# Expert shares stored four times in DRAM, each quarter of the partitions spread from its own copy

### Which function is being tuned?

```python
def _moe(tokens, router_w, w1, b1, w2, b2):
    logits = tokens @ router_w.T
    probs = softmax(logits, axis=-1)
    rw, re = top_k(probs, 2)
    rw = rw / maximum(rw.sum(-1, keepdims=True), 1e-12)
    combine = zeros((N, E)).at[arange(N)[:, None], re].set(rw)
    out = tokens
    for e in range(E):                                   # E = 8 experts, D = 64
        h = gelu(tokens @ w1[e] + b1[e], approximate=False)
        out = out + combine[:, e:e + 1] * (h @ w2[e] + b2[e])
    return out
...
t = t + _moe(_ln_t(t), ...)                              # tokens are pixels, 56 x 56 x 32
```

### What does the change do?

There are four copies of the stored shares. A store has four DMAs instead of two, for each image and each half of the experts one, whose source names each of its four rows four times. A spread still has two DMAs per half of the units, but the source of each names four copies, 16 partitions from each. The counts of the semaphore `stored` follow.

```diff
+COPIES = 4
...
-    rows_dram = nc.dram_tensor("rows", [2, 2, UNITS * CHUNK], F32).ap()
+    rows_dram = nc.dram_tensor("rows", [2, COPIES, 2, UNITS * CHUNK], F32).ap()
...
-            after(act, stored, 32 * (c - 1))
+            after(act, stored, 64 * (c - 1))
...
                 for b in range(2):
                     first = 64 + EXPERTS * b
-                    sp.dma_start(rows_dram[slot].rearrange("o (e b n) -> e o b n", b=2, n=CHUNK)[:, :, b, :],
-                                 exact[first:first + EXPERTS, slot, :]).then_inc(stored, 16)
+                    for odd in range(2):
+                        sp.dma_start(rows_dram[slot, :, odd, :].rearrange("r (e b n) -> e r b n", b=2, n=CHUNK)[:, :, b, :],
+                                     exact[first + odd:first + odd + 7:2, slot, :].unsqueeze(1)
+                                     .broadcast_to([4, COPIES, CHUNK])).then_inc(stored, 16)
...
-                sp.wait_ge(stored, 32 * (c + 1))
+                sp.wait_ge(stored, 64 * (c + 1))
                 for odd in range(2):
                     sp.dma_start(weights[slot][64 * odd:64 * odd + 64, 4 * half:4 * half + 4, :]
                                  .rearrange("p u n -> p (u n)"),
-                                 rows_dram[slot, odd, 4 * half * CHUNK:(4 * half + 4) * CHUNK].partition_broadcast(64)
+                                 rows_dram[slot, :, odd, 4 * half * CHUNK:(4 * half + 4) * CHUNK].unsqueeze(1)
+                                 .broadcast_to([COPIES, 64 // COPIES, 4 * CHUNK])
                                  ).then_inc(weights_ready[slot][half], 16)
```

### What did one profiled run look like?

One profiled execution on the slowest core, in us unless ns is written; L12 is line 12 of the kernel. 1 busy time (PEld: TensorE's weight loads), 2 busy tenths in 40 slices (PEclk: granted clock), 3 DMA queues, 4 the chain that ended last, 5 costly groups with the idle time before them and its releaser, 6 DMA issues.

```text
span 314.8 us, 4723 instructions; the slowest of 8 cores (300.6 to 314.8 us)
## 1 busy us (share of the span) xinstructions
PE 261.8 (83%) x1380; PEld 174.0 (55%) x1380; DVE 197.5 (63%) x478; ACT 171.6 (54%) x388; POOL 114.0 (36%) x228
## 2 busy tenths in 40 slices
PE   4595798689899889796997899699699979987956
PEld 4594768454576456363554575456357646553422
DVE  0655955993557634564894868569395766966533
ACT  1637845365712657374565467467446756756521
POOL 5007830850110443442544334325334434444000
PEclk9978659657955767797999599789969979999978
DMA  6997000000000004659757593775849659668690
GB/s 155 284 338 240 0 1 2 1 0 2 0 2 0 2 0 111 132 109 220 160 118 153 117 229 91 154 177 123 196 107 199 160 117 215 169 146 208 157 226 29
DMA packets 12368, 38.15 MB, mean 121 GB/s; under 512 B 2916, under 2 KB 7876, under 8 KB 12104
## 3 DMA queue, kind: packets, MB, share of 16 engines
q1 hardware_dynamic: 12344, 37.86, 50.0%
HBM read 34.20 MB, written 3.65 MB: 120 GB/s over the span
## 4 chain that ended last, share of the span: by engine, by line
DMA 26%; PE 25%; issue 12%; POOL 10%; DVE 9%; ACT 9%; SPq 7%; DVEq 0%; POOLq 0%
DMA prob<-rows 13%; DMA early<-rows 7%; PE ps L1249 5%; PE ps L1271 3%; DMA rows<-exact 3%; DVE prob L1420 3%; POOL rstd L1437 3%; DMA prob<-in_b 3%; SPq L1527 2%; DVE negmax L1082 2%; PE ps L528 2%; POOL uts L1444 2%; POOL early L1155 2%; PE ps L1196 2%; ACT ps L1327 2%
## 5 line engine op out<-in xcount | busy, mean ns | idle before, releaser
L1327 ACT ACTIVATE ps<-ps,b 128x448 f32<-128x448 f32 x112 | 64.9, 606 | 29.8 <-PE ps L1249 28.8
L1249 PE MATMUL ps<-us,w1h 128*128 128x448 f32 x112 | 52.7, 470 | 22.7 <-DVE prob L1420 22.6
L1271 PE MATMUL ps<-prob,w 128*64 128x448 f32 x224 | 57.1, 607 | 2.0 <-DVE prob L1420 2.0
L1249 PEld LDWEIGHTS ps<-us,w1h 128*128 128x128 f32 x112 | 23.6, 210 | 53.5 <-issue 50.9
L1420 DVE TENSOR_TENSOR prob<-ps,prob 128x448 f32<-128x448 f32 x56 | 33.2, 617 | 31.5 <-DMA prob<-rows 25.5
L1249 PE MATMUL ps<-us,w1l 128*128 128x448 f32 x112 | 45.0, 402 | 0.0
L1420 DVE TENSOR_TENSOR prob<-ps,early 128x448 f32<-128x448 f32 x56 | 32.8, 616 | 14.8 <-DMA early<-rows 9.2
L1444 POOL TENSOR_TENSOR uts<-sq,uts 112x512 fp32r<-112x512 f32 x14 | 18.0, 1284 | 23.0 <-ACT uts L1300 23.0
L890 ACT ACTIVATE prob<-ps 119x512 f32<-119x512 f32 (+1 forms) x32 | 17.6, 596 | 15.2 <-PE ps L535 15.0
L1271 PEld LDWEIGHTS ps<-prob,w 128*64 128x64 f32 x224 | 13.9, 145 | 21.4 <-issue 11.9
L1249 PEld LDWEIGHTS ps<-us,w1l 128*128 128x128 f32 x112 | 24.2, 216 | 0.8
(11 more groups left out here) (134 smaller groups left out, 479.5 us busy)
## 6 DMA issues: line engine op xcount, KB each, us to landing
early<-rows SPq DMA_DIRECT2D x28, 448.0 KB, 7.5
prob<-rows SPq DMA_DIRECT2D x28, 448.0 KB, 7.5
xp<-in_x SPq DMA_DIRECT2D x14, 224.0 KB, 8.1
out_x<-xp SPq DMA_DIRECT2D x14, 224.0 KB, 2.0
prob<-in_k_resize SPq DMA_DIRECT2D x1, 1792.0 KB, 12.6
poolm<-in_k_pool SPq DMA_DIRECT2D x1, 1015.0 KB, 10.0
den<-parts_rows SPq DMA_DIRECT2D x4, 128.0 KB, 10.0
rows<-exact SPq DMA_DIRECT2D x28, 14.0 KB
```

Of the source, the lines that this page charges most:

```text
L1249: i = pe.matmul(bank(P_Z[u % 4], 128, CHUNK), w[:, 128 * e:128 * e + 128], us[:, c % RING, b, :], start=(w is w1h), stop=(w is w1l))
L1271: pe.matmul(ps[C * b:C * b + C, P_Y, 0:CHUNK], w2[:, e, :], hidc[:, u % HIDC, :], start=False, stop=(e == EPAIRS - 1), skip_group_check=Tr ...
L1327: act.activation(z, z, ACT.Gelu, bias=b1[:, u // 2:u // 2 + 1]).then_inc(hid_ready, 1)
```

### How fast was the old version?

| what | value |
|---|---|
| time, median of 2 runs | 315.4 us (314.38 to 316.43) |
| the profiled execution's own time | 316.57 us |
| its span on the slowest core | 314.8 us |
| TensorE, VectorE, ScalarE, GpSimd busy | 83%, 63%, 54%, 36% |
| the loading queue's packets, share of 16 engines | 50.0% |
| share of the chain that ended last: spread into `prob`, spread into `early`, store | 13%, 7%, 3% |
| first and last issue of a spread | 119.6 us, 297.6 us |
| two issues of the store from 203.57 us on | 1.32 us |

### What was expected?

The prediction took the spread's transfer, carried by four engines at 80 GB/s, to bound the kernel: 119.6 us to the first spread + 14 chunks x 23 us + 12 us = 454 us; it predicted 450 us, range 360 to 595.

### Faster or slower?

New time over old: 1.574, so slower.

The changed kernel takes 497.87 us (median of 11 runs, 490.47 to 501.07) against 314.81 us (median of 10 runs) for the kernel before: the ratio is 1.574, with a 95% interval of 1.563 to 1.585. The ratios here compare the fast runs of both kernels, because some executions of any of them come out longer by some per cent, so they differ a little from the quotient of the medians. The profiled execution has a span of 494.4 us on its slowest core, 179.6 us more than the 314.8 us of the kernel before.

What follows compares the result with a forecast made beforehand.

Steps and rivals of the forecast that it cites:

- the sum: Whole kernel: first spread at 119.6 us, 14 chunks of 23 us, 12 us after the last transfer, making 454 us.
- the gap: Between one chunk's spread and the next: no time was forecast, 14 chunks of 23 us simply followed each other.
- the larger store: Store of the shares: four issues instead of two, about 1.3 us added a chunk, on some eight passes of the chain.
- The engine count: Spread: its source begins with four copies, so four engines carry it instead of 16, as in the four-row store.
- The rate of one engine: Spread: each of the four engines gives about 20 GB/s, together 80 GB/s, 23 us a chunk against about 13.
- The ends of the range: Spread at 13.9 GB/s an engine: 33 us a chunk, end near 594 us; at twice that, 17 us and 365.
- The rival: Spread keeps 16 engines; copies give 2 us against 1.3 lost, some eight passes; chances: faster 0.08, within 2% 0.09.

### Why was the prediction right?

The forecast was that four engines, in place of 16, would carry the spread, because its source now begins with four copies, and that the kernel would be slower: 450 us, range 360 to 595. The kernel took 497.87 us, so the direction, the mechanism and the range held, and the cause is shown. What the sum missed is the gap between two transfers and the larger store. With the spread's source beginning with 2, 4, 8 and 16, the share of the DMA engines in it was 0.12, 0.25, 0.52 and 1.01, and the times were 737, 498, 429 and 337 us. The last of these keeps the four copies and only puts 16 repeats ahead of them, and so takes 161 of the 183 us back. In a spread of these four, 2, 4, 8 and 16 packets were under way at once for most of the time (98%, 94%, 82% and 74% of a stretch of 5 to 12 us).

- **The engine count, read from the store of the kernel before.** There a transfer whose pattern begins with four rows showed at most two tenths of the engines. That was thin evidence, two short bursts of 0.1 to 0.2, but it pointed to the right mechanism. The Trainium skill, "DMA: Bandwidth & Descriptors", section "Why a DMA increments its semaphore by 16 and not by 1", says that the engines used are the largest number up to 16 that divides the outermost size of both patterns; the four shares above agree.
- **The rate of one engine, put at 20 GB/s.** It measured 22 GB/s (88 / 16 / 0.25, 342 to 354 us) to 25 GB/s. The guess that an engine does better with fewer beside it held for four, and not for eight (14.5 GB/s).
- **The sum, which was 41 us short** (454 against the span of 494.4). It took 23 us a chunk, as if one transfer followed the other without a gap, a first spread at 119.6 us and 12 us at the end. Measured from one spread's first issue to the next: 28.3 us for the first five steps (124.88 to 266.27 us) and 24.5 us for the other eight (to 462.52 us), 26.0 us on average. So the 3.0 us a step that were missing make 39 of the 41 us. The start, at 124.9 us, makes 5.3, of which 3.7 lie ahead of the first store and so ahead of the change. The last chunk with the end, 31.9 us instead of 35, takes 3 back. The 3.0 us are the difference of two misses that by luck partly cancelled: at the 88 to 103 GB/s measured, the 1.835 MB of a chunk take 18 to 21 us and not 23, so 4 to 7 us of the later steps of 24.5 us go beyond the spread's own bytes, where the sum had nothing.
- **The gap, a term put at nothing.** The store for the next chunk is issued while a spread is in flight and lands only behind it: from the store's first issue to the spread's it took 4.2 to 4.4 us in the first two chunks, where no spread was in flight, and about 6.6 us in most later ones. The next spread, which waits for that store, was issued at 316.47 us, 1.0 us after the spread in flight had landed, and the DMA engines stood at a share of 0.10 from 315.5 to 318.5 us. In the first step SyncE also waited 21.9 us for a 16 KB store of the attention (8.3 before). The same section of that page of the Trainium skill says that a transfer on fewer than 16 engines takes the lowest-numbered ones, which would put store and spread on the same four; the profile doesn't number the engines, but the waits fit.
- **The ends of the range.** They were worked out with the rate that one engine had before, 13.9 GB/s, and with twice that. The first gives 594 us, as stated; the second gives 363 us, or 370 with a chunk rounded to 17 us, and not 365, which changes nothing.
- **The larger store, put at 1.3 us a chunk on about eight passes.** With the store of four copies kept and the spread put back, the kernel took 339.52 us: 24 us more than before. From store to spread it was 61.3 us instead of 41.7 in the 14 chunks together, 1.4 us a chunk, of which the added issues are 1.3. So the price of the issues was right, but it returns in every chunk: the term, some 10 us, was less than half of the 24. The sum of 454 us left it out altogether; its 23 us a chunk are the bytes alone.
- **The rival, that all 16 engines stay and the copies give up to 2 us a spread.** With the source written as 16 repeats first and the four copies inside, all 16 engines carried the spread, and the kernel took 337 us. The transfer was no faster than from one copy (229 against 231 GB/s), and the time 3 us below the 339.52 us with one copy, which is too little to tell from noise. So with all engines kept four copies are slower too, by 22 us, because the larger store is still paid.

By the medians, 22 to 24 of the 183 us belong to the store of four copies and 158 to 161 to the spread on four engines.

### What carries over to other kernels?

Read the DMA share in a transfer's own window, not only its rate: a steady 0.25 or 0.5 while everything waits for it was here the sign that the transfer's pattern left engines out, and putting a 16 first in place of a 4 was worth 161 us with the same bytes. Where a copy or a broadcast is added to a transfer, keep the added dimension inside. And a small store that a large transfer waits for, round after round, costs its issues in every round; doubling them took 1.3 us in each of 14.

### What did the runs show that was not expected?

- One DMA engine moved 13.9 GB/s in the spread with 16 at work, 14.5 with eight and 25 with four. Halving the engines from 16 to eight nearly halved the spread's rate (about 229 to 121 GB/s), but from eight to four it only fell to 103. The packets show the same: the median one of 7 KB took 0.28 us with two or four engines at work, 0.48 us with eight and 0.53 us with 16. Why this changes between four and eight stays open.
- With two engines the issue itself was held up: the four issues of a spread took 8.9 to 11.4 us of SyncE's time in 13 of the 14 chunks, and 2.3 us in one, against 2.3 to 3.1 us with four engines.
- Sixteen reads of each of four copies were carried no faster than 64 of one (229 against 231 GB/s).
- The longer waits also reach TensorE: from 306.0 to 309.5 us, around the end of a wait for a spread in which TensorE stood idle for 7.4 us, its granted clock was 0.50, that is 1.2 GHz. Over the whole run the mean matmul of the first expert layer went from 470 to 537 ns. Half of the chain is the transfers of the spreads (29% and 21% of the span); what the clock adds was not separated.
